# A new order of work, new sharing between engines and new PSUM banks in an eight-core attention and feed-forward kernel

**Trace summary.** The page is one execution under the profiler, slowest core; times in us unless marked ns, Lnnn a source line. Parts: engine busy times, 40 slices in busy tenths (PEclk is TensorE's granted clock), DMA queues, the critical chain, the costliest instruction groups (busy, mean ns, idle before and its releaser), DMA issues.

```text
span 129.3 us, 3005 instructions; the slowest of 8 cores (125.9 to 129.3 us)
## 1 busy us (share of the span) xinstructions
PE 113.6 (88%) x826; PEld 76.2 (59%) x828; DVE 97.0 (75%) x196; ACT 66.8 (52%) x118; POOL 45.5 (35%) x57
## 2 busy tenths in 40 slices
PE   5998998399999999789999999999999999989300
PEld 5976686278766865653543444547887876745200
DVE  3745598995589814942996889789999999999810
ACT  4567486926530334038627576894263855494100
POOL 6417069393760000000000000207259972539900
PEclk9999999959999999999999999999999999999975
DMA  1999799920261170694000000000000000112741
GB/s 53 233 268 269 277 392 299 312 103 0 77 252 44 40 314 10 112 388 154 0 5 0 5 3 0 5 3 0 0 10 0 0 0 0 40 41 85 297 168 48
DMA packets 7626, 13.92 MB, mean 108 GB/s; under 512 B 810, under 2 KB 1578, under 8 KB 7604
## 3 DMA queue, kind: packets, MB, share of 16 engines
q1 hardware_dynamic: 7604, 13.66, 33.1%
HBM read 11.29 MB, written 2.11 MB: 104 GB/s over the span
## 4 chain that ended last, share of the span: by engine, by line
PE 68%; DMA 8%; issue 6%; SPq 4%; ACT 4%; DVE 4%; DVEq 1%; ACTq 0%
PE bank L234 9%; PE bank L235 8%; PE bank L236 8%; DMA wk_raw<-in_L_cond_Wk 8%; PE bank L1281 6%; PE bank L1293 6%; SPq L321 4%; PE bank L1323 4%; PE bank L1242 3%; PE four_banks L1266 3%; PE bank L1188 2%; PE four_banks L1270 1%; PE four_banks L1272 1%; PE four_banks L1268 1%; PE bank L1190 1%
## 5 line engine op out<-in xcount | busy, mean ns | idle before, releaser
L503 POOL TENSOR_TENSOR O_lo<-ou,O_hi 128x256 fp32r<-128x256 f32 x12 | 9.9, 851 | 49.2 <-ACT O_hi L588 49.2
L575 ACT ACTIVATE pr<-four_banks 128x1024 f32<-128x1024 f32 x16 | 15.8, 1023 | 13.3 <-PE four_banks L1272 13.3
L837 DVE TENSOR_REDUCE mx<-bank 128x4 f32<-128x512 f32 x16 | 10.5, 687 | 5.4 <-PE bank L1242 5.2
L234 PE MATMUL bank<-wo_hi,O_hi 128*128 128x512 f32 x32 | 13.1, 410 | 0.0
L236 PE MATMUL bank<-wo_hi,O_lo 128*128 128x512 f32 x32 | 12.7, 396 | 0.0
L235 PE MATMUL bank<-wo_lo,O_hi 128*128 128x512 f32 x32 | 12.7, 396 | 0.0
L828 DVE TENSOR_REDUCE mx<-four_banks 128x8 f32<-128x1024 f32 x8 | 9.5, 1221 | 3.3 <-PE four_banks L1234 3.2
L593 ACT ACTIVATE sq_junk<-bank 128x512 bf16<-128x512 f32 x8 | 4.8, 597 | 11.4 <-PE bank L236 11.4
L234 PE MATMUL bank<-x_hi,wq_hi 128*128 128x512 f32 x16 | 7.3, 456 | 2.6 <-DVE q_lo L820 2.6
L820 DVE TENSOR_TENSOR q_lo<-bank,q_hi 128x512 fp32r<-128x512 f32 x8 | 5.3, 678 | 5.1 <-ACT q_hi L558 5.1
L517 POOL TENSOR_TENSOR xr<-xm,xr 128x512 f32<-128x512 f32 x6 | 7.9, 1335 | 2.2 <-DVE xm L915 2.2
(11 more groups left out here) (165 smaller groups left out, 281.9 us busy)
## 6 DMA issues: line engine op xcount, KB each, us to landing
x_raw<-in_xT SPq DMA_DIRECT2D x8, 256.0 KB, 8.5
xr<-in_x SPq DMA_DIRECT2D x2, 1024.0 KB, 8.5
out<-xr SPq DMA_DIRECT2D x7, 256.0 KB, 2.6
wq_raw<-in_L_cond_Wq SPq DMA_DIRECT2D x4, 256.0 KB, 5.9
wk_raw<-in_L_cond_Wk SPq DMA_DIRECT2D x4, 256.0 KB, 9.7
wv_raw<-in_L_cond_Wv SPq DMA_DIRECT2D x4, 256.0 KB, 10.0
wo_raw<-in_L_cond_Wo SPq DMA_DIRECT2D x1, 1024.0 KB, 12.9
rhs_raw<-in_L_ffn_rhs SPq DMA_DIRECT2D x1, 1024.0 KB, 5.2
```

Source lines behind the costliest of these rows:

```text
L234: nc.tensor.matmul(out_ap, lhs_hi(k), rhs_hi(k), start=(k == 0), stop=False)
L503: ns.tensor_tensor(O_lo[:, g, tok], ou[b][:, g, tok], O_hi[:, g, tok].bitcast(F32), ALU.subtract).then_inc(o_lo.of(b, i, g), 1)
L575: nc.scalar.activation(pr[:, (n4(b, g) - 1) % 2, heads, :], four_banks[:, heads, :], ACT.Exp, scale=SCALE).then_inc(ex_done, 1)
L837: nc.vector.reduce_max(columns[:, :, c % 2], bank_of("MX", b, c, t)[:, :].rearrange("p (r k) -> p r k", k=P), AX.X).then_inc(mx_red[1], 1)
```

**Old kernel.**

| what | us |
|---|---|
| time, median of 3 (130.26 to 130.41) | 130.39 |
| the profiled execution's own time | 130.87 |
| its span on core 0, the slowest | 129.3 |
| spans of the other cores | 125.9 to 127.0 |
| TensorE busy | 113.6 |
| VectorE busy | 97.0 |
| ScalarE busy | 66.8 |
| GpSimd busy | 45.5 |

**Task.**

```python
def cond_ref(x, mask, conditioning, Wq, Wk, Wv, Wo, rms_scale, Wc, bc):   # 16 heads of 32
    q, k, v = proj(Wq), proj(Wk), proj(Wv)                # x @ W.T, by head
    scores = jnp.where(mask, -jnp.inf, einsum('bhsd,bhtd->bhst', q, k) * scale)
    out = einsum('bhst,bhtd->bhsd', softmax(scores), v)   # -> (B, S, E), S = E = 512
    out = out @ Wo.T
    xn = out / sqrt(mean(out * out, -1) + EPS) * rms_scale
    mod = silu(conditioning) @ Wc.T + bc
    shift, sc = jnp.split(mod, 2, axis=-1)
    return xn * (1.0 + sc[:, None, :]) + shift[:, None, :]
def ffn_ref(lhs, rhs):                                    # rows of lhs, columns of rhs rounded to int8
    lhs_scale, rhs_scale = absmax(lhs, 2) / 127, absmax(rhs, 0) / 127
    acc = round(lhs / lhs_scale) @ round(rhs / rhs_scale)
    return acc * lhs_scale * rhs_scale
x + ffn_ref(cond_ref(x, mask, cond, ...), rhs)
```

**Patch.** No instruction of arithmetic is added or taken away. Newly drawn are the order of the calls on all five engines and of the loads, the tables of who does what, and the order of items in the eight PSUM banks. Two waits differ: an exponential also waits for the weighted values of two groups before, and the copies into the key block wait until all four zeroings are done. Some of the tables, and the lists of the banks 0 and 5:

```diff
 LO = {
-    "dve": (("x0", 0), ("wq", 0), ("x0", 1), ("wq", 2), ("x0", 3), ("wq", 3), ("wk", 0), ("wk", 1), ("x1", 0),
-        ("x1", 3), ("wv", 1),),
-    "pool": (("wq", 1), ("x0", 2), ("wk", 2), ("wk", 3), ("x1", 1), ("x1", 2), ("wv", 0), ("wv", 2), ("wv", 3),
-        ("wo", 0), ("wo", 1), ("wo", 3), ("wo", 2),),
+    "dve": (("wq", 0), ("x0", 0), ("wq", 1), ("x0", 1), ("wq", 2), ("wk", 0), ("wq", 3), ("x0", 3), ("x1", 0),
+        ("wk", 2), ("wk", 3), ("x1", 1), ("x1", 2), ("wv", 0), ("wv", 1), ("wv", 2),),
+    "pool": (("x0", 2), ("wk", 1), ("x1", 3), ("wo", 2), ("wo", 1), ("wo", 3), ("wo", 0), ("wv", 3),),
 }
 OC = {
-    "act": ((0, 0), (0, 2), (1, 1), (1, 3),),
-    "dve": ((0, 1), (0, 3), (1, 0), (1, 2),),
+    "act": ((0, 2), (0, 3), (1, 0), (1, 1), (1, 2), (1, 3),),
+    "dve": ((0, 0), (0, 1),),
 }
 OL = {
-    "dve": ((0, 0, 2), (0, 0, 0), (0, 0, 3), (0, 1, 0),),
-    "pool": ((0, 0, 1), (0, 1, 1), (0, 1, 2), (0, 1, 3), (1, 0, 1), (1, 0, 3), (1, 0, 2), (1, 0, 0), (1, 1, 0),
-        (1, 1, 1), (1, 1, 3), (1, 1, 2),),
+    "dve": ((0, 0, 0), (0, 0, 1), (0, 0, 2), (0, 0, 3), (0, 1, 0), (0, 1, 2), (1, 0, 0), (1, 1, 1),),
+    "pool": ((0, 1, 1), (0, 1, 3), (1, 0, 1), (1, 0, 2), (1, 0, 3), (1, 1, 0), (1, 1, 3), (1, 1, 2),),
 }
...
 RC = {
-    "act": ((1,), (2,),),
-    "dve": ((0,), (3,),),
+    "act": ((2,), (0,), (1,), (3,),),
 }
 BANKS = (
-    (("K", 0), ("MX", 0, 0), ("MX", 0, 1), ("MX", 0, 2), ("SC", 0, 0), ("MX", 0, 3), ("SC", 0, 1), ("SC", 0, 2),
-        ("SC", 0, 3), ("SC", 1, 0), ("SC", 1, 1), ("SC", 1, 2), ("SC", 1, 3), ("FL", 0),),
...
-    (("Q", 0, 1), ("Q", 1, 0), ("Q", 1, 1), ("MX", 1, 0, 0), ("MX", 1, 0, 2), ("MT", 0, 1), ("MX", 1, 1, 1),
-        ("MX", 1, 1, 3), ("MT", 1, 0), ("MX", 1, 2, 2), ("MX", 1, 3, 0), ("MX", 1, 3, 3), ("RT", 1), ("RT", 3),
-        ("RSM",), ("WO", 0, 0), ("WO", 0, 3), ("WO", 1, 2), ("QT", 0, 2), ("QT", 1, 1), ("FF", 1, 1),),
...
+    (("MX", 0, 0), ("MX", 0, 1), ("MX", 0, 2), ("MX", 0, 3), ("SC", 0, 0), ("SC", 0, 1), ("MT", 0, 1),
+        ("SC", 0, 2), ("SC", 0, 3), ("MX", 1, 2, 1), ("SC", 1, 0), ("SC", 1, 1), ("MX", 1, 3, 3), ("MT", 1, 1),
+        ("SC", 1, 2), ("SC", 1, 3), ("PV", 1, 2), ("QT", 0, 0), ("RT", 2), ("QT", 1, 0), ("FF", 1, 0), ("FL", 0),),
...
+    (("Q", 0, 1), ("KT", 0), ("Q", 1, 1), ("KT", 1), ("PV", 0, 0), ("MX", 1, 1, 0), ("MX", 1, 1, 3),
+        ("MT", 1, 0), ("MX", 1, 3, 0), ("PV", 1, 1), ("WO", 1, 0), ("WO", 1, 3), ("QT", 1, 2),),
...
```

The waits and the loads:

```diff
@@ -358,7 +358,7 @@
 
                 def key_block(b, r):
                     sp.wait_ge(ks_hi_cp, b + 1)
-                    sp.wait_ge(zeroed, 2)
+                    sp.wait_ge(zeroed, 4)
                     heads = slice(r * D, (r + 1) * D)
                     sp.dma_start(kb[heads, :, r, :].bitcast(F32), ks_hi[heads, b, :, :].bitcast(F32)).then_inc(kb_in, 16)
 
@@ -372,39 +372,39 @@
                         sp.wait_ge(residual.of(b, t), residual.count(b, t) + i)
                         sp.dma_start(out[b, t * P:(t + 1) * P, half], xr[b][:, t, half]).then_inc(stored, 16)
 
+                load("wq", 0)
                 load("x0", 0)
-                load("wq", 0)
+                load("wq", 1)
+                load_mask()
                 load("x0", 1)
-                load("wq", 1)
+                load("wq", 2)
                 load("x0", 2)
-                load("wq", 2)
+                load("wk", 0)
+                load("wq", 3)
                 load("x0", 3)
-                load("wq", 3)
-                load_mask()
-                load("wk", 0)
                 load("wk", 1)
+                load("x1", 0)
                 load("wk", 2)
+                load("x1", 1)
                 load("wk", 3)
-                load("x1", 0)
-                load("x1", 1)
                 load("x1", 2)
+                load("wv", 0)
                 load("x1", 3)
-                load("wv", 0)
+                load("wv", 3)
                 load("wv", 1)
                 load("wv", 2)
-                load("wv", 3)
                 load_small()
+                load_rhs()
                 load_wo()
-                load_rhs()
                 key_block(1, 2)
                 key_block(1, 0)
                 key_block(1, 3)
                 key_block(1, 1)
+                load_residual(0)
+                load_residual(1)
                 store_mod()
                 load_gains(0)
                 load_gains(1)
-                load_residual(0)
-                load_residual(1)
                 store(0, 0)
                 store(0, 1)
```

GpSimd, and ScalarE in its early and last part:

```diff
@@ -444,45 +444,35 @@
...
-                split_lo("wv", 2)
-                split_lo("wv", 3)
-                split_lo("wo", 0)
+                split_lo("wk", 1)
+                split_lo("x1", 3)
+                split_lo("wo", 2)
                 split_lo("wo", 1)
                 split_lo("wo", 3)
-                split_lo("wo", 2)
-                output_low(0, 0, 1)
+                split_lo("wo", 0)
+                split_lo("wv", 3)
+                inverse_norm(0, 0)
                 output_low(0, 1, 1)
-                output_low(0, 1, 2)
+                inverse_norm(0, 1)
                 output_low(0, 1, 3)
-                inverse_norm(0, 0)
-                inverse_norm(0, 1)
                 output_low(1, 0, 1)
+                output_low(1, 0, 2)
+                inverse_norm(0, 2)
                 output_low(1, 0, 3)
-                output_low(1, 0, 2)
-                output_low(1, 0, 0)
-                inverse_norm(0, 2)
                 inverse_norm(0, 3)
                 output_low(1, 1, 0)
-                output_low(1, 1, 1)
+                inverse_norm(1, 0)
                 output_low(1, 1, 3)
-                inverse_norm(1, 0)
                 output_low(1, 1, 2)
                 inverse_norm(1, 1)
                 inverse_norm(1, 2)
+                inverse_norm(1, 3)
                 add_residual(0, 0)
-                inverse_norm(1, 3)
                 add_residual(0, 1)
                 add_residual(0, 2)
-                add_residual(0, 3)
-                add_residual(1, 1)
+                add_residual(1, 0)
                 add_residual(1, 2)
 
 
...
@@ -571,6 +561,7 @@
                         lo.made(act, "wq", 1)
                         lo.made(act, "wq", 0)
                     need(act, den_mm, n4(b, g) - 2)
+                    need(act, pv_mm, n4(b, g) - 2)
                     heads = slice(2 * pair, 2 * pair + 2)
                     nc.scalar.activation(pr[:, (n4(b, g) - 1) % 2, heads, :], four_banks[:, heads, :], ACT.Exp,
                                          scale=SCALE).then_inc(ex_done, 1)
...
-                split_hi("wq", 3)
-                split_hi("wk", 0)
+                split_hi("x1", 0)
                 split_hi("wk", 1)
                 split_hi("wk", 2)
                 split_hi("wk", 3)
-                split_hi("x1", 0)
                 split_hi("x1", 1)
+                query_high(0, 0)
+                query_high(0, 1)
                 split_hi("x1", 2)
-                keys_left()
-                query_high(0, 0)
                 split_hi("x1", 3)
-                query_high(0, 1)
-                query_high(0, 2)
-                query_high(0, 3)
                 split_hi("wv", 0)
                 keys_high(0)
+                query_high(0, 2)
                 split_hi("wv", 1)
+                query_high(0, 3)
                 split_hi("wv", 2)
+                keys_left()
                 split_hi("wv", 3)
+                key_rows_high(0)
                 mod_exp()
-                query_high(1, 0)
-                key_rows_high(0)
+                keys_high(1)
                 split_hi("wo", 0)
                 split_hi("wo", 1)
-                keys_high(1)
+                query_high(1, 0)
                 split_hi("wo", 2)
                 split_hi("wo", 3)
-                value_copy(1)
-                key_rows_high(1)
                 query_high(1, 1)
                 copy_maxima(0, 0)
+                key_rows_high(1)
                 exponentials(0, 0, 0)
...
                 output_high(1, 1, 2)
+                turned_copy(0, 1)
                 output_high(1, 1, 3)
-                square(1, 0)
-                quantize(0, 1)
                 square(1, 1)
-                turned_copy(0, 0)
                 quantize(0, 2)
+                quantize(0, 3)
                 square(1, 2)
-                quantize(0, 3)
+                rhs_copy(2)
+                rhs_copy(0)
+                rhs_copy(1)
+                rhs_copy(3)
                 quantize(1, 0)
                 square(1, 3)
-                turned_copy(0, 1)
                 turned_copy(0, 2)
-                quantize(1, 1)
+                turned_copy(0, 3)
+                turned_copy(1, 1)
                 turned_copy(1, 0)
                 quantize(1, 2)
-                turned_copy(1, 1)
+                quantize(1, 3)
                 turned_copy(1, 2)
-                quantize(1, 3)
```

(337 more changed lines are left out.)

44 lines of the change are left out of this document (9 added, 35 removed), and 29 rows, old and new, of the table BANKS.

**After the run.** New time over old: 1.0201, so slower.

The kernel takes 132.9 us after the change (131.98 to 133.88, 4 runs) against 130.3 us (130.14 to 130.41, 4 runs). The ratio is 1.0201, 95% interval 1.0126 to 1.0275: it takes longer, and whether by more than 2% stays open, as the interval holds 1.02. A second measurement gave 1.0182 (1.0117 to 1.0246). Its ratio goes by the fast executions, without one of the kernel before at 143.5 us, whose cores 4 and 5 had a mean clock of 0.81, and two of the kernel after at 133.0 and 133.8 us. The runs also scatter more than before: the spans of the eight cores in the profiled execution go from 126.0 to 132.3 us, where before seven of them stood between 125.9 and 127.0.

The account below looks back on a forecast made before the run. The prediction took TensorE, busy 113.6 of 129.3 us profiled, to set the end, with some 8.5 us of idle and slow-clock time within reach. Sum: 130.4 - 2.0 - 1.5 + 1.5 = 128.4 us, range 125.8 to 131.6 us.

Parts of the forecast that it names:

- half of it back, and half of the clock's loss: 2 us: TensorE's 2.6 us wait for a query's low part and 1.6 us clock loss over 25 to 48 us: 2 us back.
- The rival that came true: Wo load behind rhs load lands late, ScalarE holds TensorE some 3 us, second clock drop: 132 us; slower overall 0.25.
- The tail: From 88 us: output projections inside batch 1's attention, earlier rounding, last tile turned before last product but one: 1.5 us back.
- The charges of 1.5 us against the gain: VectorE about 3 us more low parts, rhs copies behind ScalarE's projection, scores waiting for banks holding maxima: 1.5 us added.

**Why the prediction was wrong.**

The prediction was 128.4 us, faster with a chance of 0.66; measured were 132.9 us, outside its range of 125.8 to 131.6 us and on the other side.

**The main cause.** The new order of loads puts Wo behind the rhs load, whose issue waits for batch 1's keys. Wo is issued near 26 us instead of near 16 us and arrives at 34 to 39 us. ScalarE works in a fixed order and rounds Wo ahead of batch 1's first query, so on the slowest core the finished query waits 8 us in its bank. TensorE waits 2.2 to 5.8 us for that bank, and on seven of eight cores it is granted less than the full clock for a while after it. With Wo put back ahead of rhs and nothing else altered, the new order took 126.3 us where it took 132.9 us on the same chip, and 130.4 us was the time of the kernel before. With the same late transfer but Wo's roundings moved back in ScalarE's order it took 128.8 us on another chip, beside 130.8 us for the kernel before there. The loss is thus the place of waiting work in a fixed order, and the order of two lines is worth 6.6 us.

**The step that failed: "half of it back, and half of the clock's loss: 2 us".** The prediction held that TensorE's longest pause, the 2.6 us for a query's low part, would shrink, since other work now stands in its place, and its sum held nothing for the late Wo load. That old pause did vanish: from 8 to 25 us TensorE is busy 16.95 of 17 us. But a longer one of the same kind, for the low part of the next batch's query, opened at about 35.7 us, and the clock lost 2.7 us on the slowest core instead of 1.6 us. Instead of -2.0 us the term should have read -2.6 - 1.6 + 5.8 + 2.7 = +4.3 us for the slowest core. The other listed waits of TensorE, the start's 1.5 us left out, fell there from 3.9 to 2.6 us, and 129.3 + 4.3 - 1.3 = 132.3 us is the span of the slowest core after the change.

**The rival that came true was named and left out of the sum.** The prediction's way to the slower side was exactly this chain, at "some 3 us" and 132 us, with a chance of 0.25 for slower as a whole. The chain was right; that 132 us lies so near 132.9 us is in part luck, as the wait was 5.8 us on the slowest core and not 3, and the old pause and its slow stretch, 4.2 us, went away whole. The wait could have been worked out from the profile before: its issue list has the rhs at 5.2 us from issue to landing and Wo at 12.9 us behind other traffic, and its chain of waits has the last chunk of x1 split at 22.1 us (high) and 23.3 us (low), so that batch 1's keys could not be done before about 25 us. With 5.2 us for each of the two transfers Wo lands near 35.5 us, with 12.9 us near 38. In the new order ScalarE has nothing to do between the keys of batch 1 and Wo, and TensorE has some 10 us of work between those keys and the query that needs the bank (24 query matmuls of 0.23 us, six of the values, one group of key rows and three of maxima): it stands from 35 us. Behind the landing come two roundings, the query's copy and its low part, 2.5 us at 0.6 to 0.7 us each. That comparison gives by estimate a wait of 3 to 5.5 us as the likely case.

**The tail: right in kind, too large in size.** The forecast was 1.5 us back in the last part. Turning the last tile ahead of the last product but one was to remove the 1.0 us wait for a copy; it is gone, and so is a 0.7 us wait of the same kind. But new waits of 1.2 us came there (0.5 us at the turning of rhs, 0.3 us for a low part of GpSimd, twice 0.2 us with no releaser in the profile). This is compared on core 1, which had neither a long wait nor a slow clock before; with the Wo load put back it spans 124.0 us instead of 126.7 us. TensorE's listed waits there fall from 5.1 us (1.2 + 1.1 + 1.0 + 0.7 + 0.5 + 0.4 + 0.2, the start's 1.5 left out) to 2.3 us, about that difference; 2.3 us of it lie ahead of the tail and 0.5 us in it.

**The charges of 1.5 us against the gain: too much.** VectorE was said to get about 3 us more. It was busy 94.8 us after against 97.0 us before on the slowest cores, so with the low parts taken over and the output and rhs copies given up its load did not rise. No wait of TensorE for a rhs copy is listed. The scores waited 0.4 us for an exponential and for no maxima.

**The one slow core of before was the same thing in small.** Core 0 spanned 129.3 us and the others 125.9 to 127.0 us. It had waited 2.6 us for a query's low part where others waited 0.4 to 1.8 us, and its clock was 0.83 from 20 to 30 us where theirs was 1.00. 1.4 us more wait than core 1 and 1.7 us of clock make 3.1 us, near the difference of 2.6 us. The new order with the Wo load put back has neither, and this fits its 4.1 us below the kernel before although core 1's waits fell by only 2.8 us; no run takes that old pause out alone.

**What to carry to other kernels.**

When an order of loads is changed, look for the wait in front of each issue: a transfer inherits every wait of the transfers ahead of it on the same issuing engine (here Wo was issued near 26 instead of 16 us), and each engine that takes its data in a fixed order hands the delay on to all that stands behind. Compare, from the trace of before, the earliest landing of the moved load with the moment at which the first thing behind its consumer is needed. A pause of TensorE can cost more than its length, so an estimate for a new pause should carry the slow stretch behind it too, here up to 2.7 us for 5.8 us, but nothing for the 2.2 us on core 1.

**What the runs showed of the hardware.**

The granted clock showed three values here. At full clock the 512-column matmuls of the queries start every 0.23 us. After its pauses TensorE ran at 0.50, the lower level of 1.2 GHz, with starts of 0.43 us. A third value, 0.81, came in stretches of full activity: with the Wo load put back TensorE was busy without a gap from 10 to 30 us, and it had 0.81 from 20 to 30 us on all eight cores of one chip. On another chip the same kernel was granted 1.00 from 18 to 34 us, and it took 126.3 us instead of 127.7 us. 16 us at 0.86 is by estimate 2.2 us, somewhat more than the 1.4 us between the two times. The Trainium skill, "TensorE: Matmul & The Clock Gate", Part 1, describes a peak-current limiter that takes a whole die to 13/16 of the clock, 0.81, in matmul work on several of its cores, and holds it there while the load lasts. By that rule, the level agrees, and so does its coming nearly together, near 16 us on cores 0 to 3 and near 17 us on cores 4 to 7. The rest does not agree, and the measurement decides. By 31 to 32 us the clock was back at 1.00, although TensorE was busy at least 28.7 of the 29 us from 31 to 60 us. In the kernel before with only its two loads exchanged, rhs ahead of Wo (144.2 us in one run), cores 6 and 7 were at 0.81 from 23 to 36 us, while cores 4 and 5 of the same die kept 1.00. The other chip did not show it under the same kernel; what sets the two chips apart was not tried.

Also unexpected was how unequal the same transfer was on the eight cores: Wo, 1 MB, needed 8.8 to 12.4 us from issue to landing in one execution of the kernel after. In the kernel before it needed 11.4 to 13.7 us, and that was harmless, because it landed before ScalarE came to it on seven cores and 0.3 us late on one. In the kernel after the spread went on into the waits of 2.2 to 5.8 us and the spans of 126.0 to 132.3 us.
